# One layer per batch formed on the chip for the last nine batches, and the last block's second half in one group of eight

## The chip, the cores and the metric

The kernel runs on one core of a Trainium2 chip. The metric is device time in microseconds (us), the median of several runs. The engines are TensorE (PE, matrix products; PEld its weight loads), VectorE (DVE), ScalarE (ACT), GpSimd (POOL) and SyncE (SP), which here only issues DMAs. Each engine works through its own instructions in order and waits for others by semaphores.

## The reference

`x` is 16 batches of 512 tokens of 512 features. Four layers are applied, each added to its input. What the change touches is the last layer, and the end of the third, whose sums over time feed it:

```python
x = x + L0(x, cond)      # gated Haar transform
x = x + L1(x)            # recurrence: h = tanh(x_t @ Wx + b + h @ Wh)
# L2: f, i = sigmoid(x @ Wf.T + bf), sigmoid(x @ Wi.T + bi); c = x @ Wh.T + bh
f, i = f / (f + i + eps), i / (f + i + eps)
logc = cumsum(log(f + eps), time)
hidden = cumsum(exp(logc[-1] - pad(logc)[:-1]) * i * c, time) + exp(logc) * cond
x = x + hidden
# L3: xw = gelu(layernorm(cond) @ w1 + b1) @ w2 + b2
x_a, x_b = split(xw)     # each [16, 512, 8], rank 8, one pair per batch
layer = base_layer[None] + einsum('bdr,bkr->bdk', x_a, x_b)
out = x + einsum('btc,bco->bto', x, layer)
```

## The kernel before

**Tiling.** The 512 features are four chunks of 128 partitions. Time is cut into 16 blocks of 32 steps; in blocks 0 to 15 TensorE runs the recurrence step by step and fills the rest of each step with the products of the gates of the block before. Per block and chunk the information (`nst`, spilled to `n_d`) and the state without it (`xt`, spilled to `x2_d`) leave for memory.

**The last block** has its gates after the recurrence. Its work on VectorE (`shares_of`: sum, reciprocal, share; `later` and `decay_half`: suffix scans and a decay scan; `following` and `last_info`: block totals and the last information scan), ScalarE (`forget_half`, `total_half`) and GpSimd (`forget_product`, `add_half`, `later_share`) is done by groups of batches, `group`: batches 0 to 7, then 8 to 11, then 12 to 15. The first group is done ahead of the last stage. The others are woven into it by the tables `REST_*`, which give for a slot k = 4 b + m (batch b, chunk m) the chunk and group to be worked on: group 1 at slots 8 to 23, group 2 at slots 24 to 39.

**The last stage** goes batch by batch, b = 0 to 15, four chunks each.
- SyncE loads `n` and `x` of batch b + 2 in halves (`load`), the rank-8 factors of batch b + 1 (`load_factor`, four DMAs into `xbt`), and stores the outputs of b - 1 (`store`). Ahead of batches 8 and 12 it spills the group's last 32 steps (`spill_half`, eight DMAs) and waits until they have landed.
- VectorE (`hidden`, L1734 and L1737) multiplies `n` by the decay to the end of the sequence and adds it to `x`. Its queue goes on to the `REST_*` items of that slot.
- ScalarE (`x3_high`, L1055) rounds the result to its high part, GpSimd (`x3_low`, L1308) subtracts to get the low part.
- TensorE (`chunk_products`, L791) computes, per chunk, for four quarters of 128 tokens, high x base high, low x base high, high x base low: 48 products of 512 columns per batch, into five PSUM banks in rotation (`obank`: four `bank`s and `spare`). Doubling the input (x + x layer) is done by adding the identity to the base.
- The rank-8 part does not go through the layer: `factor_products` (L773) forms x x_a per batch in `recb`, ScalarE and GpSimd split it (`y_high`, `y_low`), and eight `rank products` (L830: four with 16 rows, four with 8, one row group of 32 for each quarter) multiply it by x_b at the batch's end. For b up to 3 (`JOINED`) the factor products of a batch stand ahead of its own last chunk; from batch 4 on they stand behind the rank products of the batch before, and wait for all four of its sums.
- ScalarE (`put_out`, L1080) scales each quarter into an output buffer, all four after the rank products; the order on ScalarE is chunks 0 and 1 of batch b, four outputs of b - 1, chunks 2 and 3.

All orders are written out by hand; each engine's queue is the order of the calls.

Of the kernel before, what the change touches and what calls it, by code (L numbers as in the profile page):

```python
# [14 lines left out]
PAIR = 2 * RANK  # L15
EPS2 = 1e-8
# [113 lines left out]
def build(nc, a, out):  # L130
    with ExitStack() as ctx:  # L131
# [12 lines left out]
        xs_d = nc.dram_tensor("xs_d", [B, 2, RANK, D], F32, kind="Internal").ap()  # L144

        ident, twice = sb("ident", [P, P]), sb("twice", [P, P])
        condT = sb("condT", [P, C, PADB])
        xt = [sb(f"xt{q}", [P, C, TOK]) for q in range(XT)]
# [76 lines left out]
        braw = late1[:]  # L225
        xbraw, xbh, xbl = (xt[1][:, n, :] for n in range(3))
# [9 lines left out]
        pz2, restart2 = own[:, 2, 0:B // 4 * SEG], own[:, 3, 0:B // 4 * SEG]  # L236
        cand = xt[(NBLK - 2) % XT]
        group = [slice(0, HALF), slice(HALF, HALF + B // 4), slice(HALF + B // 4, B)]
# [5 lines left out]
        xbs = [xbt[:, q, :] for q in range(2)]  # L244
# [4 lines left out]
        def suffix_of(m, h):  # L249
            n = group[h].stop - group[h].start  # L250
            return sfx[:, m, group[h], :] if m < 2 else own[:, m, B // 4 * SEG:(B // 4 + n) * SEG].rearrange("p (b t) -> p b t", t=SEG)

        def quarter(b, t):
            return obank[(NT * b + t) % len(obank)]
# [17 lines left out]
        s_S, s_t, s_vs, s_F, s_pp, s_rr, s_ci, s_V, s_cr, s_gp, s_x6, s_lowp, s_e3, s_e3h, s_e3l = (  # L272
            sem("u_" + s) for s in "s_S s_t s_vs s_F s_pp s_rr s_ci s_V s_cr s_gp s_x6 s_lowp s_e3 s_e3h s_e3l".split())
        l_z = sem("l_z")
        d_xar, d_xb, d_xs, d_base, s_xat, s_xah, s_xal, s_xbh, s_xbl, s_b2, s_bh, s_bl = (
            sem("b_" + s) for s in "d_xar d_xb d_xs d_base s_xat s_xah s_xal s_xbh s_xbl s_b2 s_bh s_bl".split())
# [24 lines left out]
        def scanned(m, h):  # L301

            return 4 * C * (NBLK - 1) + rank(m, h) + (m + 1 if h == 0 else C)

        def final(m, h):

            return C * (NBLK - 1) + rank(m, h)

# [8 lines left out]
        def _(sp):  # L317
# [42 lines left out]
            def factors_out(g):  # L360
                sp.wait_ge(s_lr, g + 1)
                for e in range(C):
                    src, d0 = lr[g % 2][e * PADB:e * PADB + B], (g % 2 * C + e) * (D // RANK)
                    dst = xa_d.rearrange("r b d -> b r d") if g < 2 else xb_d
                    sp.dma_start(dst[:, :, d0:d0 + D // RANK], src).then_inc(d_lr[g % 2], 16)

# [55 lines left out]
            for j in range(1, NBLK):  # L422
                if j == NBLK - 3:
                    for e in range(2):
                        sp.wait_ge(d_lr[e], 16 * C * 2)
# [1530 lines left out]
```

## Time and profile before

| | us |
|---|---|
| Median of 3 runs | 1358.27 (1358.06 to 1359.37) |
| The profiled execution, its own time | 1357.41 |
| Its span in the trace | 1355.3 |
| TensorE busy | 1332.3 (98%) |
| VectorE busy | 1015.8 (75%) |
| ScalarE busy | 834.7 (62%) |
| GpSimd busy | 861.7 (64%) |

Some 2 us lie around the span. The granted TensorE clock was 0.996 of full speed over the span. The recurrence ends at about 1104 us, the last block's gates run to about 1150 us, and the rest is the last stage. A row of the trace gives the start from the span's beginning and the duration; the end of a TensorE instruction is modelled, so distances between starts are the better measure there.

### The profile page before, as it was taken

The page shows a single profiled execution, that of the slowest core. Times are in us where ns is not written, and L with a number is a line of the kernel's source. Part 1 is how long each engine was busy: PE and PEld are TensorE (multiplying, and loading weights), DVE is VectorE, ACT ScalarE, POOL GpSimd, SP SyncE. Part 2 cuts the span into 40 slices and gives each one's busy share as a digit, 9 for nine tenths or more (in the row PEclk, how much of TensorE's full clock was granted, in tenths as well). Part 3 has the DMA queues.
Part 4 walks back from the last instruction along what each step waited for, and adds up shares of the span by engine and source line. Part 5 has one row for each costly group of instructions (what it writes and reads, how often), then busy time and mean ns, then how long its engine had stood idle before and what let it go on. Part 6 is the DMA issues. An engine that isn't in the chain of part 4 may idle for free. (4 is left out here: it accounts for less than half of the span.)

```text
span 1355.3 us, 51743 instructions
## 1 busy us (share of the span) xinstructions
PE 1332.3 (98%) x21239; PEld 897.5 (66%) x21239; DVE 1015.8 (75%) x2766; ACT 834.7 (62%) x2801; POOL 861.7 (64%) x827
## 2 busy tenths in 40 slices
PE   8999999999999999999999999999999998999998
PEld 6656666666666666666666666666666654777776
DVE  5756888777777777777777777777767789887551
ACT  4488576767666666666666666666666653435332
POOL 3255767676767676767676767676777674464442
PEclk9999999999999999999999999999999999999999
DMA  9771040404040405050504050514040554878782
GB/s 371 289 258 38 3 80 18 80 19 80 18 81 18 85 13 89 14 90 11 87 11 88 10 88 11 88 35 72 11 65 10 97 104 90 278 263 269 244 294 107
DMA packets 304299, 134.76 MB, mean 99 GB/s; under 512 B 273073, under 2 KB 275249, under 8 KB 300866
## 3 DMA queue, kind: packets, MB, share of 16 engines
q1 hardware_dynamic: 303600, 131.10, 38.1%
q8 instruction: 168, 2.75, 0.9%
q14 instruction: 65, 0.53, 0.2%
q10 hardware_dynamic: 466, 0.38, 0.1%
HBM read 80.07 MB, written 51.38 MB: 97 GB/s over the span
## 5 line engine op out<-in xcount | busy, mean ns | idle before, releaser
L853 ACT ACTIVATE hs<-pre 128x64 f16<-128x64 f32 x512 | 131.2, 256 | 349.3 <-DVE pre L1674 342.7
L1685 DVE TENSOR_TENSOR hs<-konst,hs 128x64 f16<-128x64 f32 x512 | 114.1, 223 | 172.7 <-ACT konst L854 170.7
L543 PEld LDWEIGHTS aux<-hs,scanS 128*128 128x128 f16 x4096 | 138.3, 96 | 68.4 <-ACT konst L854 5.8
L543 PEld LDWEIGHTS recb<-hs,scanS 128*128 128x128 f16 x4080 | 137.6, 96 | 68.7 <-ACT konst L854 9.7
L1169 POOL TENSOR_TENSOR stage<-stage,gates 128x256 f32<-128x256 f32 x120 | 84.7, 727 | 117.0 <-DVE stage L1461 117.0
L543 PE MATMUL aux<-hs,scanS 128*128 128x16 f16 x4096 | 140.3, 169 | 3.5 <-ACT konst L854 2.0
L554 PE MATMUL aux<-hs,scanS 128*128 128x32 f16 x4096 | 141.1, 176 | 0.0
L543 PE MATMUL recb<-hs,scanS 128*128 128x16 f16 x4080 | 139.9, 169 | 1.3 <-ACT hs L853 1.1
L554 PE MATMUL recb<-hs,scanS 128*128 128x32 f16 x4080 | 140.6, 176 | 0.0
L1308 POOL TENSOR_TENSOR x3l<-xt,x3h 128x512 fp32r<-128x512 f32 (+1 forms) x64 | 78.4, 1243 | 83.7 <-ACT x3h L1055 83.7
L858 ACT ACTIVATE hbuf<-pre 128x64 f32<-128x64 f32 x512 | 122.6, 239 | 0.0
L554 PEld LDWEIGHTS aux<-hs,scanS 128*128 128x128 f16 x4096 | 120.5, 96 | 0.0
L554 PEld LDWEIGHTS recb<-hs,scanS 128*128 128x128 f16 x4080 | 120.0, 96 | 0.1
L1461 DVE RECIPROCAL stage<-stage 128x64 f32<-128x64 f32 x240 | 114.2, 516 | 0.0
L1161 POOL TENSOR_TENSOR xt<-xt,hbuf 128x512 f32<-128x512 f32 x64 | 97.3, 1521 | 25.7 <-DVE ratio L1430 17.6
L1522 DVE TENSOR_TENSOR_SCAN sfx<-gst,inv,spare 128x132 f32<-128x132 f32 x240 | 108.0, 452 | 0.0
L854 ACT ACTIVATE konst<-pre 128x64 f32<-128x64 f32 x512 | 107.0, 209 | 0.0
L1159 POOL TENSOR_SCALAR hbuf<-hbuf,sup 128x512 f32<-128x512 f32 (+1 forms) x60 | 95.9, 1598 | 16.3 <-ACT hbuf L858 16.3
L1674 DVE TENSOR_REDUCE pre<-aux 128x64 f32<-128x128 f32 x256 | 72.8, 284 | 41.5 <-PE aux L554 38.1
L1142 POOL TENSOR_TENSOR x1l<-xt,x1h 128x512 f16<-128x512 f32 x56 | 64.3, 1160 | 59.7 <-ACT x1h L864 59.7
L1674 DVE TENSOR_REDUCE pre<-recb 128x64 f32<-128x128 f32 x255 | 72.3, 283 | 24.9 <-PE recb L554 21.0
L598 PE MATMUL bank<-x2l,wc_h 128*128 128x512 f16 x240 | 90.8, 378 | 0.0
(311 smaller groups left out, 3708.4 us busy)
## 6 DMA issues: line engine op xcount, KB each, us to landing
xt<-in_x SPq DMA_DIRECT2D x64, 256.0 KB, 4.0
out<-scanS SPq DMA_DIRECT2D x63, 256.0 KB, 2.7
n_d<-nst SPq DMA_DIRECT2D x60, 256.0 KB, 4.1
x_d<-xt SPq DMA_DIRECT2D x60, 256.0 KB, 4.8
xt<-x_d SPq DMA_DIRECT2D x28, 512.0 KB, 6.5
stage<-in_w SPq DMA_DIRECT2D x11, 1024.0 KB, 7.2
xw<-n_d SPq DMA_DIRECT2D x14, 512.0 KB, 6.0
late<-n_d SPq DMA_DIRECT2D x14, 512.0 KB, 6.3
```

The costliest lines, as they stand in the source:

```text
L543: nc.tensor.matmul(sums[t % 2][:, m, 0, :], wh_lo[:, k, m * P:(m + 1) * P], hs[:, k, 0, :], start=False, stop=False, skip_group_check=True)
L554: last = nc.tensor.matmul(sums[t % 2][:, m].rearrange("p a b -> p (a b)"), wh_hi[:, k, m * P:(m + 1) * P], hs[:, k].rearrange("p a b -> p ...
L598: last = nc.tensor.matmul(to[:], w[:, k, m * P:(m + 1) * P], act[:, k, :], start=(e == 0), stop=(e == GM - 1))
L853: nc.scalar.activation(hs[:, :, 0, :], pre[t % 2][:], ACT.Tanh, scale=unscale).then_inc(s_h, 1)
L854: nc.scalar.activation(hps, pre[t % 2][:], ACT.Tanh, scale=unscale).then_inc(s_h, 1)
L858: nc.scalar.activation(hbuf[:, t % (RING * OCT)], pre[t % 2][:], ACT.Tanh, scale=unscale).then_inc(s_hb, 1)
L1159: nc.gpsimd.tensor_scalar(steps, steps, sup[:, C + j:C + j + 1], None, ALU.mult).then_inc(s_hx, 1)
L1161: last = nc.gpsimd.tensor_tensor(xs, xs, hbuf[:, r:r + hi].rearrange("p t c b -> p c b t"), ALU.add)
L1461: nc.vector.reciprocal(piece, piece).then_inc(s_r, 1)
L1522: nc.vector.tensor_tensor_scan(dst, src, restart[:, ::-1], inv[:, C - 1:C], ALU.mult, ALU.add).then_inc(s_S, 1)
L1674: nc.vector.tensor_reduce(pre[t % 2][:], sums[t % 2].rearrange("p c a b -> p c b a"), axis=AX.X, op=ALU.add).then_inc(s_pre, 1)
L1685: nc.vector.tensor_tensor(hs[:, :, 1, :], hps, hs[:, :, 0, :], ALU.subtract).then_inc(s_hs, 1)
```

## The change

**Whole layers.** For batches 7 to 15 (`WHOLE` = 7) the full layer, base plus x_a x_b, is formed on the chip, once per batch, and the batch's 48 products use it in place of the base. Per layer there are four small products of 24 rows (the high x high, low x high, high x low parts of the factors, `TRIPLE`), one per chunk, in two pairs (`layer_products`), into `spare` and `recb`; VectorE adds the base to each (`layer_sum`), ScalarE rounds it (`layer_high`), GpSimd subtracts (`layer_low`). The pairs of batch b + 1 stand in batch b, the first behind chunk 0, the second behind the first quarter of chunks 2 and 3. Those of batch 7 stand in batch 6 behind chunks 0 and 2. Batches 7 to 15 have no factor products, no `y` and no rank products. Two layers exist at a time, one in the base's place, one in `xtr`, which lies over the buffers of blocks 14 and 15 and is free once the second half's spills have landed.

**Order inside a batch.** From batch 7 on chunks 2 and 3 are computed quarter by quarter (`last_chunks`), so each quarter ends at its own time. Outputs use four banks from batch 5 on. ScalarE's order has the layer pieces between the outputs.

**Factors.** Left factors are kept by batch too (`xr_d`, `xas_d`), and `load_factor` has eight DMAs for b of 7 and more. The base is loaded in block 14 instead of 13, into another buffer.

**One group of eight.** `group` is now batches 0 to 7 and 8 to 15; the `REST_*` tables have one group at slots 8 to 23 and nothing at 24 to 39. There is one set of spills, ahead of batch 8.

The diff, cut to its core:

```diff
 def rest_at(first, gap=2):
-    return {FIRST_REST + 16 * e + first + gap * m: (m, e + 1) for e in range(2) for m in range(C)}
+    return {FIRST_REST + first + gap * m: (m, 1) for m in range(C)}
...
-        group = [slice(0, HALF), slice(HALF, HALF + B // 4), slice(HALF + B // 4, B)]
+        group = [slice(0, HALF), slice(HALF, B)]
...
         def quarter(b, t):
-            return obank[(NT * b + t) % len(obank)]
+            return obank[(NT * b + t) % len(obank)] if NT * b < len(bank) * len(obank) else bank[t]
...
             def load_factor(b):
                 q = b % 2
-                if b >= 2:
+                if b >= WHOLE + 2:
+                    sp.wait_ge(s_L, part_of(b - 2, C))
+                elif b >= 2:
                     sp.wait_ge(s_op, NT * (b - 1))
...
+                for t in range(NT if b >= WHOLE else 0):
+                    sp.dma_start(xas[q][t * PADB:t * PADB + TRIPLE].bitcast(F32),
+                                 xas_d[b].rearrange("n r d -> (n r) d")[:, t * P:(t + 1) * P]).then_inc(d_xbs[q], 16)
...
                 if b >= 1:
-                    if b + 1 < B and b >= 1:
+                    if b + 1 < WHOLE + 2:
                         load_factor(b + 1)
+                    if WHOLE <= b < B - 2:
+                        load_factor(b + 2)
                     for t in range(NT):
                         store(b - 1, t)
...
-                if b + 3 in (HALF, HALF + B // 4):
+                if b + 3 == HALF:
                     for m in range(C):
-                        spill_half("n", m, 1 if b + 3 == HALF else 2)
-                        spill_half("x", m, 1 if b + 3 == HALF else 2)
+                        spill_half("n", m, 1)
+                        spill_half("x", m, 1)
...
+            def bank_emptied(b, t):
+                if NT * b + t == len(bank):
...
+                else:
+                    pe.wait_ge(s_o, NT * b + t - (len(bank) if b < len(obank) + 1 else NT - 1))
...
+            def last_chunks(b):
+                for m in range(C // 2, C):
+                    chunk_ready(b, m)
+                for t in range(NT):
+                    if t == 1 and b + 1 < B:
+                        layer_products(b + 1, 1)
+                    for m in range(C // 2, C):
+                        last = quarter_products(b, m, t)
...
+            def layer_products(b, r):
+                if r == 0:
+                    pe.wait_ge(d_xbs[b % 2], factors_in(b))
+                    if b == WHOLE:
+                        pe.wait_ge(s_yf, WHOLE)
+                        pe.wait_ge(s_o, len(bank) * len(obank))
+                if b > WHOLE or r:
+                    pe.wait_ge(s_L, part_of(b, 2 * r))
+                for e in range(2):
+                    c = 2 * r + e
+                    rows = slice(c * PADB, c * PADB + TRIPLE)
+                    nc.tensor.matmul(lbank[e][:], xas[b % 2][rows], xbs[b % 2][rows], start=True, stop=True,
+                                     tile_position=(c * PADB, 0)).then_inc(s_D, 1)
...
+            for b in range(WHOLE):
...
+                    for m in range(C - 1):
+                        chunk_products(b, m)
+                        if b == WHOLE - 1 and m < 3 and m != 1:
+                            layer_products(WHOLE, m // 2)
...
+            for b in range(WHOLE, B):
+                chunk_products(b, 0)
+                if b + 1 < B:
+                    layer_products(b + 1, 0)
+                chunk_products(b, 1)
+                last_chunks(b)
...
+            for b in range(WHOLE, B):
+                x3_high(C * b)
+                layer_high(b, 0)
+                layer_high(b, 1)
+                x3_high(C * b + 1)
+                x3_high(C * b + 2)
+                put_out(b - 1, 0)
+                layer_high(b, 2)
+                layer_high(b, 3)
+                put_out(b - 1, 1)
+                put_out(b - 1, 2)
+                x3_high(C * b + 3)
+                put_out(b - 1, 3)
...
+            def layer_sum(b, m):
+                n = part_of(b, m)
+                dve.wait_ge(s_D, n + 1)
+                if n >= 2:
+                    dve.wait_ge(s_Ll, n - 1)
...
+                nc.vector.tensor_tensor(formed[m % 2], lbank[m % 2][:], braw[:, m, :], ALU.add).then_inc(s_L, 1)
...
+            for b in range(WHOLE, B):
+                hidden(C * b)
+                layer_sum(b, 0)
+                layer_sum(b, 1)
+                hidden(C * b + 1)
+                hidden(C * b + 2)
+                layer_sum(b, 2)
+                layer_sum(b, 3)
+                hidden(C * b + 3)
```

The line numbers of the changed kernel differ, so its rows are shown apart. First VectorE at slot 8, the first of the `REST_*` items. Before (L1776, L1781, L1785 are sum, reciprocal and share):

```order
L1734 TENSOR_TENSOR aux<-xw,konst 128x512
L1737 TENSOR_TENSOR xt<-xt,aux 128x512
L1776 SCALAR_TENSOR_TENSOR gates<-gates 128x128
L1781 RECIPROCAL gates<-gates 128x128
L1785 TENSOR_TENSOR gates<-gates 128x128
L1734 TENSOR_TENSOR aux<-xw,konst 128x512
L1737 TENSOR_TENSOR xt<-xt,aux 128x512
```

and now:

```order
L1865 TENSOR_TENSOR aux<-xw,konst 128x512
L1868 TENSOR_TENSOR xt<-xt,aux 128x512
L1907 SCALAR_TENSOR_TENSOR gates<-gates 128x256
L1912 RECIPROCAL gates<-gates 128x256
L1916 TENSOR_TENSOR gates<-gates 128x256
L1865 TENSOR_TENSOR aux<-xw,konst 128x512
L1868 TENSOR_TENSOR xt<-xt,aux 128x512
```

The same instructions stand at the same place, with 256 columns for 128.

Second, SyncE's queue around the spills ahead of batch 8: `xt<-x_d` is the load of batch 7, `n_d` and `x_d` the spills, `xbt<-xs_d` and `ys<-xas_d` the factors of batch 7, `out` the outputs of batch 5. Before:

```order
L478 DMA xt<-x_d 128x1024 x2
L339 DMA n_d<-nst 128x4x32
L339 DMA x_d<-xt 128x4x32
L339 DMA n_d<-nst 128x4x32
L339 DMA x_d<-xt 128x4x32
L339 DMA n_d<-nst 128x4x32
L339 DMA x_d<-xt 128x4x32
L339 DMA n_d<-nst 128x4x32
L339 DMA x_d<-xt 128x4x32
L487 DMA xbt<-xs_d 16x512 x4
L491 DMA out<-scanS 128x512 x4
```

and now:

```order
L503 DMA xt<-x_d 128x1024 x2
L361 DMA n_d<-nst 128x8x32
L361 DMA x_d<-xt 128x8x32
L361 DMA n_d<-nst 128x8x32
L361 DMA x_d<-xt 128x8x32
L361 DMA n_d<-nst 128x8x32
L361 DMA x_d<-xt 128x8x32
L361 DMA n_d<-nst 128x8x32
L361 DMA x_d<-xt 128x8x32
L514 DMA xbt<-xs_d 24x512 x4
L516 DMA ys<-xas_d 24x128 x4
L521 DMA out<-scanS 128x512 x4
```

The spills have eight batches in each piece for four, and the factors are eight DMAs for four.

Third, TensorE. Before, at the end of batch 14 (L830 rank products, L773 factor products of batch 15):

```order
L791 MATMUL spare<-wx_lo,x3h 128x512
L830 MATMUL bank<-xbt,ys 128x512 x3
L830 MATMUL spare<-xbt,ys 128x512
L830 MATMUL bank<-xbt,ys 128x512 x3
L830 MATMUL spare<-xbt,ys 128x512
L773 MATMUL recb<-xt,xa 16x128 x16
L791 MATMUL bank<-wx_hi,x3h 128x512
L791 MATMUL bank<-wx_hi,x3l 128x512
```

and now, at the second pair of layer 15 in the middle of batch 14 (L866):

```order
L816 MATMUL bank<-wx_hi,x3l 128x512
L816 MATMUL bank<-wx_lo,x3h 128x512
L866 MATMUL spare<-xbt,ys 128x512
L866 MATMUL recb<-xbt,ys 128x512
L816 MATMUL bank<-wx_hi,x3h 128x512
L816 MATMUL bank<-wx_hi,x3l 128x512
L816 MATMUL bank<-wx_lo,x3h 128x512
```

The seam between batches is gone, and a pair of small products lies inside one.

## Rows read from the trace of the kernel before

**Rows 1.** Stretches: time, busy us of PE, PEld, DVE, ACT, POOL; clock, DMA, GB/s.

```profile
1298.00:1311.00 13.00, 13.00 (x94) 10.08 (x92) 7.07 (x12) 4.82 (x10) 5.47 (x5) 1.00 0.80 274
```

**Rows 2.** Waits of TensorE, 1152 us to the end: total, times, longest.

```profile
PE recb L773 <- DVE xt L1737: 0.7, 1, 0.7
```

**Rows 3.** TensorE in order of time: start, us, line, tiles, shapes, count.

```profile
1297.85 0.39 PE L791 MATMUL bank<-wx_lo,x3h 128*128 128x512 f32 x1
...
1298.17 0.50 PE L830 MATMUL bank<-xbt,ys 16*128 16x512 f32 x3
...
1298.84 1.07 PE L773 MATMUL recb<-xt,xa 128*16 128x128 f32 x32
...
1299.84 0.50 PE L791 MATMUL bank<-wx_hi,x3h 128*128 128x512 f32 x1
...
1300.64 0.40 PE L791 MATMUL spare<-wx_hi,x3h 128*128 128x512 f32 x1
...
1310.95 0.72 PE L830 MATMUL bank<-xbt,ys 16*128 16x512 f32 x3
```

**Rows 4.** VectorE in order of time, same columns.

```profile
1121.18 0.86 DVE L1803 TENSOR_TENSOR_SCAN sfx<-gst,inv,spare 128x132 f32<-128x132 f32 x2
...
1122.88 0.84 DVE L1803 TENSOR_TENSOR_SCAN sfx<-gst,inv,spare 128x132 f32<-128x132 f32 x2
...
1129.83 0.40 DVE L1776 SCALAR_TENSOR_TENSOR xw<-x1h,x1l 128x256 f32<-128x256 f32 x1
...
1132.39 0.94 DVE L1823 TENSOR_TENSOR_SCAN left<-left,fresh 128x128 f32<-128x128 f32 x1
...
1141.22 0.69 DVE L1840 TENSOR_TENSOR_SCAN nst<-gates,konst 128x256 f32<-128x256 f32 x1
...
1177.05 0.28 DVE L1776 SCALAR_TENSOR_TENSOR xw<-x1h,x1l 128x128 f32<-128x128 f32 x1
...
1178.57 0.69 DVE L1734 TENSOR_TENSOR aux<-late,konst 128x512 f32<-128x512 f32 x1
...
1190.41 0.49 DVE L1803 TENSOR_TENSOR_SCAN xw<-gst,inv,xw 128x132 f32<-128x132 f32 x1
...
1191.46 0.67 DVE L1734 TENSOR_TENSOR aux<-xw,konst 128x512 f32<-128x512 f32 x1
...
1195.44 0.42 DVE L1840 TENSOR_TENSOR_SCAN nst<-gates,konst 128x128 f32<-128x128 f32 x1
```

**Rows 5.** Waits of VectorE, 1168 to 1197 us.

```profile
DVE sfx L1803 <- ACT gst L923: 0.9, 1, 0.9
DVE left L1823 <- ACT left L931: 0.7, 2, 0.5
DVE xt L1737 <- DMA xt<-x_d: 0.6, 1, 0.6
```

**Rows 6.** VectorE in order of time: one product, twice.

```profile
1193.80 1.34 DVE L1831 TENSOR_TENSOR konst<-xt,gates 128x128 f32<-128x128 f32 x1
...
1245.48 0.48 DVE L1831 TENSOR_TENSOR konst<-xt,gates 128x128 f32<-128x128 f32 x1
```

**Rows 7.** SyncE's queue in order of time: a spill, batch 7's factors.

```profile
1215.47 0.42 SPq L339 DMA_DIRECT2D n_d<-nst  x1
...
1224.01 1.89 SPq L487 DMA_DIRECT2D xbt<-xs_d  x4
```

**Rows 8.** DMAs issued 1205 to 1235 us: count, KB, us to landing.

```profile
xbt<-xs_d SPq DMA_DIRECT2D x8, 32.0 KB, 1.8
```

**Rows 9.** TensorE in order of time: the factor products ahead of batch 6.

```profile
1222.20 1.07 PE L773 MATMUL recb<-xt,xa 128*16 128x128 f32 x32
```

**Rows 10.** ScalarE in order of time: the outputs of batch 11.

```profile
1298.93 0.69 ACT L1080 ACTIVATE scanS<-spare,itok 128x512 f32<-128x512 f32 x1 [7.17 <-PE bank L830]
1299.52 1.83 ACT L1080 ACTIVATE scanS<-bank,itok 128x512 f32<-128x512 f32 x3
```

**Rows 11.** VectorE in order of time: its last two outputs.

```profile
1350.06 1.41 DVE L1907 TENSOR_SCALAR scanS<-bank,itok 128x512 f32<-128x512 f32 x2 [22.82 <-PE bank L830]
```

More of the change, by code:

```diff
@@ L15 @@
 PAIR = 2 * RANK
+TRIPLE = 3 * RANK
+WHOLE = 7
 EPS2 = 1e-8
@@ L243, in build @@
         yf = [xar[:, q * P:(q + 1) * P] for q in range(2)]
-        xbs = [xbt[:, q, :] for q in range(2)]
+        xbs, xas = [xbt[:, q, :] for q in range(2)], [ys[:, q, 2 * P:3 * P] for q in range(2)]
+        layer = [whole, (xtr[0][:], xtr[(NBLK - 2) % XT][:])]
+        formed = [own[:, e, :] for e in range(2)]
+        lbank = [spare, recb]
         yp = [recb[:, 0:P], turned]
@@ L301, in scanned, with factors_in, before_whole, part_of @@
         def scanned(m, h):
-            return 4 * C * (NBLK - 1) + rank(m, h) + (m + 1 if h == 0 else C)
+            return 4 * C * (NBLK - 1) + 2 * rank(m, h)
         def final(m, h):
             return C * (NBLK - 1) + rank(m, h)
+        def factors_in(b):
+            return 16 * NT * sum(1 if e < WHOLE else 2 for e in range(b % 2, b + 1, 2))
+        def before_whole(b):
+            return C * WHOLE + (C - 1) * (b - WHOLE)
+        def part_of(b, m):
+            return C * (b - WHOLE) + m
         def loaded(eng, kind, k):
@@ L776, in factor_products, with layer_of, quarter_products @@
                     last.then_inc(s_yp, 1)
-            def chunk_products(b, m):
-                q = b % 2
+            def layer_of(b):
+                return (bhi, blo) if b < WHOLE else layer[(b - WHOLE + 1) % 2]
+            def quarter_products(b, m, t):
+                q, tok, (high, low) = b % 2, slice(t * P, (t + 1) * P), layer_of(b)
+                for e, (x3, w) in enumerate(((x3hi, high), (x3lo, high), (x3hi, low))):
+                    last = nc.tensor.matmul(quarter(b, t)[:], x3[q][:, m, tok], w[:, m, :], start=(m == 0 and e == 0),
+                                            stop=(b >= WHOLE and m == C - 1 and e == 2))
+                return last
@@ L1120, in high_and_rest @@
                     total_half(*REST_TOTAL[k])
-            for b in range(1, B):
+            for b in range(1, WHOLE):
                 high_and_rest(C * b)
@@ L1369, in _, with layer_low @@
             y_low(0)
-            for k in range(C, SLOTS):
+            def layer_low(b, m):
+                pool.wait_ge(s_Lh, part_of(b, m) + 1)
+                high, low = layer[(b - WHOLE + 1) % 2]
+                nc.gpsimd.tensor_tensor(low[:, m, :], formed[m % 2], high[:, m, :].bitcast(F32), ALU.subtract).then_inc(s_Ll, 1)
+            for k in range(C, C * WHOLE):
                 x3_low(k)
@@ L1721, in later_blocks @@
             def later_blocks(b, first, end):
-                dve.wait_ge(s_F, rank(end - 1, next(h for h in range(3) if b < group[h].stop)))
+                dve.wait_ge(s_F, rank(end - 1, next(h for h in range(2) if b < group[h].stop)))
                 nc.vector.tensor_copy(ahead[b % 2][:, first:end, :], left[:, first:end, b, :]).then_inc(s_lf, 1)
```

149 lines of the change are left out of this document (95 added, 54 removed).

## The prediction

> **What bounds the kernel now.** Read first the table of stretches, then the waits, then the order of time. I call "batch b" the stretch in which TensorE computes the 512 tokens of batch b in the last stage; it runs from about 1150 us to the end. In one such stretch TensorE is busy all the time at the full granted clock, while VectorE is busy 7.07 of 13 us, ScalarE 4.82 and GpSimd 5.47, and the DMA engines 0.80 of it [rows 1]. From 1152 us to the end TensorE waits for another engine only once, 0.7 us, for VectorE's sums of batch 4 [rows 2]. So before the change the last stage costs what TensorE issues. A batch takes 12.77 us (the round of rank products at 1298.17 and the next at 1310.95) [rows 3]. What the change adds to other engines counts only where it uses up their lead over TensorE; that lead, stage by stage, is what I look for.
>
> **Removed from TensorE.** Between the last base product of batch 11 (start 1297.85) and the fourth start after it (1300.64) lie the two rounds of rank products, the factor products of the next batch and the restart of the chain [rows 3]. That is 2.79 us in the place of four of a batch's 48 spacings; the other 44 share 12.77 - 2.79 us, 0.227 each. So the extras cost 2.79 - 4 x 0.227 = 1.88 us. Batches 7 to 15 lose their rank products and their factor products: 9 x 1.88 = -16.9 us.
>
> **Added on TensorE.** Each of these nine layers is formed by four small products in two pairs, put between base products (the pairs of batch 7 stand in batch 6). No row shows a lone pair. The nearest is one round of rank products: 0.32 us from the last base product to it (0.09 over a spacing), 0.335 for the round (two rounds take 1298.17 to 1298.84), and the three spacings after the restart (1299.84 to 1300.64) are longer by 0.12 together [rows 3]. A pair then costs 0.09 + 0.335 + 0.12, 0.55 us. From below it is 0.3 (only the round, nothing for the seams); from above 0.77, if the two matmuls of a pair run one after the other. I take 0.55, since the rows of one round start together: 18 x 0.55 = +9.9 us (5.4 to 13.9).
>
> The Trainium skill, page "TensorE: Matmul & The Clock Gate", section "Part 3: Packing small matmuls — row/col tiling", has small matmuls run together when each sits in another group of 32 rows, as the two of a pair do. The trace agrees: three rank products share the start 1298.17 [rows 3]. By that rule the pair costs one round, not two.
>
> **VectorE in batches 2 to 5.** This is the part that the words of the change hide. The last block's second half was done in two groups of four batches, the first among chunks 8 to 23, the second among 24 to 39. Now all eight batches go among chunks 8 to 23. The same number of instructions in that stretch is twice as wide. The sum, reciprocal and share of one chunk take 1.52 us start to start at 128 columns (1177.05 to 1178.57) and 2.56 at 256 (1129.83 to 1132.39), +1.04. The scans take 1.05 (1190.41 to 1191.46) and, with the second suffix scan that a group of eight needs, 1.70 (1121.18 to 1122.88), +0.65. The last scan of the info step goes from 0.42 to 0.69, +0.27 [rows 4]. TensorE needs all four sums of batch 4 (chunk 19) at the end of batch 3, because the factor products of batch 4 stand there, and it already waits 0.7 us for them [rows 2]. Before that point stand four share steps, three scan steps and two info steps: 4 x 1.04 + 3 x 0.65 + 2 x 0.27 = 6.7 us. Between 1168 and 1197 us VectorE itself waits 0.9 us for ScalarE's shifted gates, 0.7 for its totals and 0.6 for a load [rows 5]; a later VectorE finds these ready, so 2.2 us are absorbed. The rest, +4.5 us, has no cover, because the lead at this point is zero. One more scan step and two info steps before chunk 23 (+1.2) meet a lead of about the same size. I take +4.5. The bounds are 2 and 7: single VectorE instructions here vary with what GpSimd does at the time (the same product takes 1.34 us or 0.48) [rows 6], and some nine of them are hit in this stretch. After chunk 23 VectorE has less to do than before, which gives nothing, since TensorE did not wait there.
>
> **The factors of layer 7 come late.** SyncE's queue sends the eight spills of the second half, then the factors of batch 7, then the outputs of batch 5. Before, the spills began at 1215.47, and the factors went out from 1224.01, four DMAs in 1.9 us [rows 7], landing 1.8 us after issue [rows 8]. They were wanted by the rank products at the end of batch 7, most of two batches later, so the place in the queue cost nothing. Now the first pair of layer 7 stands behind the first chunk of batch 6. Batch 6 began at 1223.2, 1.0 us behind the start of its factor products at 1222.20 [rows 3, 9]; the pair is reached 12 x 0.227 = 2.7 us later, at 1225.9 on the old clock. The factors are now eight DMAs, at 0.47 us each: the last is issued at about 1227.3 and lands at 1229.1, which alone is +3.2 us of TensorE idle. The spills ahead of them carry twice the data. They took 8.5 us for half a megabyte, mostly behind loads of 2 MB; I add 2.5 us, between nothing and 5. So +5.5 us, bounds 1.5 (issue at once behind batch 5) and 8. The delay of batch 4 moves both sides together and changes nothing here. Behind the waiting pair stand the other 36 base products of batch 6, and nobody else has work to lend.
>
> **Output banks.** From batch 5 on the outputs rotate over four banks instead of five, since the fifth holds half a layer. At batch 7 the factor products (1 us) no longer lie between rank products and the next batch. ScalarE starts to empty the first bank 0.76 us after the first round begins (1298.93 against 1298.17) and needs about 0.6 for each (1.83 for three) [rows 3, 10]; TensorE would begin batch 7 0.67 after the round, and waits about 0.85. ScalarE now puts two layer pieces between the first and second output, which holds TensorE 1.0 more, and the fourth output 0.4. Batch 8's factors, queued behind the end of batch 6 in eight DMAs, add 0.2. Together +2.5 us (1 to 4). From batch 8 on each bank is finished at its own time, quarter by quarter, and ScalarE is ahead.
>
> **The steady batches 8 to 15.** TensorE needs 48 x 0.227 + 2 x 0.55 = 12.0 us. VectorE adds four sums like the product at 1178.57 (0.69) [rows 4] to at most 7.07: under 10. ScalarE adds four casts, each no longer than an output (0.69) [rows 10], to 4.82: 7.6. GpSimd adds four subtractions like the four that fill its 5.47 now, so at most 10.9 of 12.0 [rows 1]. The chain of a layer's second half is: pair at 7.4 us into the batch before, then sum, cast and subtraction of two pieces and the subtraction of the last chunk, through by 7.4 + 0.3 + 0.7 + 0.7 + 3 x 1.4 = 13.3; it is used at 12.0 + 6.0 = 18. I count no wait.
>
> **Ends.** The last output is one quarter instead of four at once: VectorE's two end operations took 1.41 us [rows 11]; now one stands there, -0.7. Eight more small writes at the start, a cast more on ScalarE and a subtraction more on GpSimd in block 15 lie beside steps in which both have idle time: +0.2 at most. The earlier base load moves from block 13 to block 14, still well ahead of its use.
>
> **Sum.** -16.9 + 9.9 + 4.5 + 5.5 + 2.5 - 0.7 + 0.2 = +5.0 us on the profiled 1357.4, so 1362.4. The median before is 0.9 above that execution, so I forecast 1363.3.
>
> **Rivals.** (a) Neither of the two waits appears: VectorE makes up its backlog, for instance because its collisions with GpSimd fall differently, and the factors arrive by 2.7 us into batch 6. Then the sum is +5.0 - 10.0 = -5.0, so 1358.3 - 5.0 = 1353.3: faster. For it speaks that rings may drain sooner when TensorE and the outputs are late; against it that the pair needs the factors 1.5 us before eight DMAs can land even with no spill ahead. It decides at 5 us for both waits together. (b) One of the two is absent or half as large: -4.5 to -5.5, 1358 to 1359, no change. (c) The steady batches do not run at 12.0. GpSimd has about 1 us left per batch, and the DMA engines, 0.80 busy before [rows 1], must bring the same loads in less time. If the sums on VectorE block GpSimd or are blocked by it, by the 0.86 between 1.34 and 0.48 [rows 6], and one such delay per batch reaches TensorE: 0.9 us x 8 = +7, 1370.
>
> The Trainium skill, page "SBUF — State Buffer", section "Who interferes with whom", says that a VectorE instruction with two SBUF inputs is locked out for the whole of a GpSimd instruction that reads SBUF, and one with at most one SBUF input is not. The two times of the same two-input product fit that [rows 6]. The sums that form the layer read one input from PSUM, so by that rule (c) would not come: 0 instead of +7.
>
> **How the numbers follow.** Forecast, both waits: 0.58, 1359.5 to 1368. (a) 0.10. (b) 0.17. (c) 0.15. The range of 8 in 10 takes in (b), the forecast and the lower part of (c): 1356 to 1369. A run can tell 0.2%, 2.7 us, from no change: faster is below 1355.6, slower above 1361.0. Faster: (a) and a sliver of (b), 0.11. Same: most of (b) and the low edge of the forecast, 0.16. Slower: 0.73.
>
> **What would show it.** In the waits of TensorE: one for VectorE's sum (the factor products) of 4 to 6 us at the end of batch 3; one for a DMA of the factors of 3 to 8 us about 2.7 us into batch 6; waits for ScalarE's outputs of 1 us at the start of batch 7; then none. The distance between batches 8 to 15 is 12.0 us. VectorE's reciprocals in batches 2 to 5 have 256 columns and 1.75 us. I am wrong if the first wait is under 2 us, if the factors' DMAs go out before the spills' backlog has drained, or if the distance of the late batches is above 12.3.

## The result, and the profile after

| | before | after |
|---|---|---|
| Median, us | 1358.16 (4 runs, 1358.03 to 1359.37) | 1375.49 (4 runs, 1375.12 to 1377.05) |
| The profiled execution, its own time | 1357.41 | 1377.05 |
| Its span | 1355.3 | 1375.1 |
| Granted clock over the span | 0.996 | 0.986 |

The ratio is 1.0124, with a 95% interval from 1.0111 to 1.0137: slower by 17.3 us, where +5 was forecast. The two profiled executions lie 0.8 us below their median and 1.6 above it, so their spans are 19.8 us apart, and it is these 19.8 that the traces can explain. The way to the cause is to lay the two traces side by side at a few fixed points. TensorE's order of time gives them: the first factor products of batch 0, and the round of rank products that closes each batch. In the changed kernel L805 are the factor products, L896 the rank products, L816 the base products and L866 the pairs that form a layer. TensorE after, in order of time:

```profile
1158.33 1.91 PE L805 MATMUL recb<-xt,xa 128*16 128x128 f32 x32 [4.60 <-DVE xt L1891]
...
1203.85 0.50 PE L896 MATMUL bank<-xbt,ys 16*128 16x512 f32 x2
...
1226.27 0.50 PE L896 MATMUL bank<-xbt,ys 16*128 16x512 f32 x3
...
1239.04 0.74 PE L896 MATMUL bank<-xbt,ys 16*128 16x512 f32 x8
...
1258.93 0.74 PE L896 MATMUL bank<-xbt,ys 16*128 16x512 f32 x8
...
1278.01 0.50 PE L866 MATMUL spare<-xbt,ys 24*128 24x512 f32 x1
...
1290.23 0.50 PE L866 MATMUL spare<-xbt,ys 24*128 24x512 f32 x1
```

TensorE before, at some of the same points:

```profile
1150.08 1.80 PE L773 MATMUL recb<-xt,xa 128*16 128x128 f32 x32 [4.63 <-DVE xt L1760]
...
1195.09 0.50 PE L830 MATMUL bank<-xbt,ys 16*128 16x512 f32 x2
...
1208.75 0.50 PE L830 MATMUL bank<-xbt,ys 16*128 16x512 f32 x3
...
1234.30 0.49 PE L830 MATMUL spare<-xbt,ys 16*128 16x512 f32 x1
```

Taking differences, piece by piece, in us:

| piece | before | after | difference |
|---|---|---|---|
| start to the first factor products of batch 0 | 1150.08 | 1158.33 | +8.25 |
| from there to the rank products of batch 0 | 5.53 | 6.02 | +0.5 |
| batches 1 to 3 | 39.48 | 39.50 | 0 |
| batch 4 | 13.66 | 22.42 | +8.8 |
| batch 5 | 12.78 | 12.77 | 0 |
| batch 6 | 12.77 | 19.89 | +7.1 |
| batches 7 to 15 and the end | 121.0 | 116.2 | -4.8 |

Four numbers carry the result: +8.25 before the last stage begins, +8.8 and +7.1 at two single places, and a gain of 4.8 at the end. The waits of TensorE after, from 1152 us on (total, times, longest), put names to the two places; the second row, 4.6 us at batch 0, was there before too:

```profile
PE recb L805 <- DVE xt L1868: 6.6, 3, 3.6
PE recb L805 <- DVE xt L1891: 4.6, 1, 4.6
PE spare L866 <- DMA ys<-xas_d: 4.1, 1, 4.1
PE bank L816 <- ACT scanS L1182: 1.4, 2, 0.9
```

The first answers to [rows 2], where it was 0.7. But 6.6 - 0.7 = 5.9 us of wait do not make +8.8, and 4.1 us and two pairs do not make +7.1. What is missing stands behind the waits. TensorE after, at the end of batch 3, and at the first pair of layer 7, 12 products into batch 6:

```profile
1209.59 0.63 PE L805 MATMUL recb<-xt,xa 128*16 128x128 f32 x8 [3.57 <-DVE xt L1868]
...
1212.62 0.63 PE L805 MATMUL recb<-xt,xa 128*16 128x128 f32 x8 [2.40 <-DVE xt L1868]
1213.18 0.80 PE L816 MATMUL bank<-wx_hi,x3h 128*128 128x512 f32 x1
1213.78 0.63 PE L816 MATMUL bank<-wx_hi,x3l 128*128 128x512 f32 x1
...
1217.79 0.39 PE L816 MATMUL spare<-wx_lo,x3h 128*128 128x512 f32 x1
1218.02 0.39 PE L816 MATMUL bank<-wx_hi,x3h 128*128 128x512 f32 x1
...
1247.86 0.53 PE L866 MATMUL spare<-xbt,ys 24*128 24x512 f32 x1 [4.13 <-DMA ys<-xas_d]
```

After the wait the products start 0.43 us apart, from about 1218 on 0.23 again. In the stretches the mean granted clock is 0.64 there, so for part of it the level was the lower one, 1.2 GHz for 2.4 (from 1213 to 1217 us alone it was 0.50):

```profile
1208.00:1221.00 13.00, 9.01 (x42) 6.62 (x43) 12.08 (x24) 4.67 (x11) 7.57 (x9) 0.64 0.69 233
1247.00:1260.00 13.00, 11.81 (x48) 8.39 (x48) 7.57 (x13) 2.77 (x5) 5.04 (x4) 0.87 0.81 283
```

What is left of the two differences is 8.76 - 5.95 = 2.8 us in batch 4 and 7.1 - 4.1 - 1.3 (two pairs at 0.66) = 1.7 us in batch 6. In batch 4, 2.2 us of it lie behind the last wait: from there to the rank products it took 13.65 us (1212.62 to 1226.27), before 11.45 (1197.30 to 1208.75). The other 0.6 lies among the factor products between the waits, which were slower and were also started anew after each wait.

The +8.25 has two parts. When the first factors are written, at 57 us, the changed kernel is already 1.85 us behind (57.40 for 55.55 in the rows below). That is ahead of any new write, and within what varies from one execution to the next: in the thirteen other profiled executions this point was reached between 55.55 and 57.53. The larger part begins there, in block 0 of the recurrence. SyncE sends the left and right factors out (`factors_out`) between loads of the weights `w2` (`unit`). SyncE's queue before (L365 writes, L351 loads of w2):

```profile
55.55 3.04 SPq L365 DMA_DIRECT2D xa_d<-gates  x4
58.64 0.43 SPq L351 DMA_DIRECT2D stage<-in_w  x1
```

and after (L387 and L389 writes, L373 loads; the rows left out are six writes between):

```profile
57.40 0.71 SPq L387 DMA_DIRECT2D xr_d<-gates  x1
58.15 1.73 SPq L389 DMA_DIRECT2D xa_d<-gates  x1
...
63.63 0.43 SPq L373 DMA_DIRECT2D stage<-in_w  x1
```

Four writes took 3.1 us, eight took 6.2, and the next load of w2 went out at 63.6 instead of 58.6. For w2 TensorE had already waited in the kernel before (33 to 125 us; L610 is the product that takes it):

```profile
PE bank L610 <- DMA stage<-in_w: 1.4, 2, 1.0
```

The stretches (columns as in [rows 1]) show the price. Before:

```profile
57.00:64.00 7.00, 7.00 (x151) 4.96 (x151) 4.59 (x18) 2.26 (x10) 0.00 (x0) 1.00 0.69 233
64.00:71.00 7.00, 7.00 (x129) 4.36 (x129) 4.40 (x17) 5.95 (x18) 3.73 (x3) 1.00 0.93 384
```

After:

```profile
57.00:64.00 7.00, 7.00 (x138) 4.44 (x135) 4.97 (x16) 2.78 (x10) 0.00 (x0) 1.00 0.21 35
64.00:71.00 7.00, 4.21 (x79) 2.65 (x78) 2.51 (x15) 2.23 (x8) 1.47 (x1) 0.97 0.94 348
```

While SyncE issues small writes, the DMA engines are 0.21 busy and move 35 GB/s instead of 233; in the next stretch TensorE works 4.21 of 7 us. In the Trainium skill, page "Perfetto Trace Analysis", section "What 'DMA-bound' means", a kernel can be bound by the sequencer that issues DMAs and not by the engines that carry them. These rows are that case: 0.21 busy engines behind a full queue.

The loads of x for a later block, before and after, stand 72.96 and 78.94 us behind the first write:

```profile
128.51 1.76 SPq L323 DMA_DIRECT2D xt<-in_x  x4
...
136.34 1.76 SPq L345 DMA_DIRECT2D xt<-in_x  x4
```

So 6.0 of the 8.25 us arise between the first write and 136 us, 1.85 before it and 0.4 later.

VectorE's steps were as wide and as long as forecast. VectorE after, at chunk 14:

```profile
1192.82 1.75 DVE L1912 RECIPROCAL xw<-xw 128x256 f32<-128x256 f32 x1
1194.61 1.43 DVE L1916 TENSOR_TENSOR x1l<-x1l,xw 128x256 f32<-128x256 f32 x1
```

The reciprocal is the 1.75 us forecast. The share behind it takes 1.43 us here and 0.42 for the chunk before (at 1185.94): the spread that [rows 6] had shown.

### The profile page after: what moved, and what is told of

Same layout as the page of the kernel before. It is cut to its first block and busy times, and to the rows that moved or that the text cites. A ratio compares the mean times of both kernels' runs of the same rounds, so it can differ in the third digit from the quotient of the medians.

```text
span 1375.1 us, 51170 instructions
## 1 busy us (share of the span) xinstructions
PE 1337.7 (97%) x20915; PEld 895.9 (65%) x20915; DVE 1028.7 (75%) x2766; ACT 855.3 (62%) x2808; POOL 904.3 (66%) x843
```

## The experiments

The kernel before was run again beside each group of experiments, with medians between 1358.2 and 1359.6, so I compare each kernel's distance from the kernel before that ran beside it.

| kernel | median, us | before beside it | distance |
|---|---|---|---|
| the changed kernel | 1375.5 | 1358.2 | +17.3 |
| e1 early writes out | 1367.4 | 1358.5 | +8.9 |
| e2 early writes alone | 1364.9 | 1358.5 | +6.4 |
| e3 group alone | 1368.9 | 1358.5 | +10.3 |
| e4 idle alone | 1366.5 | 1358.5 | +8.0 |
| e5 factor products ahead | 1369.0 | 1359.3 | +9.7 |
| e6 pairs later | 1368.1 | 1359.3 | +8.8 |
| e7 combined | 1366.7 | 1359.3 | +7.4 |
| e8 combined, spread | 1363.8 | 1359.3 | +4.5 |
| e9 own factor buffers | 1362.9 | 1359.6 | +3.3 |
| e10 spread and own | 1356.7 | 1359.6 | -2.9 |
| e11 cures, no layers | 1361.1 | 1359.4 | +1.7 |
| e12 short idle | 1361.3 | 1359.4 | +1.9 |

The first factor products of batch 0 started between 1149.7 and 1153.6 in the twelve profiled executions without the early writes, so the early part alone varies by up to 4 us from one execution to another.

**e1: the early writes out of the changed kernel.** The rest of the change is kept.

```diff
-                    dst = xr_d if g < 2 else xb_d
+                    dst = xa_d.rearrange("r b d -> b r d") if g < 2 else xb_d
                     sp.dma_start(dst[:, :, d0:d0 + D // RANK], src).then_inc(d_lr[g % 2], 16)
-                    if g < 2:
-                        sp.dma_start(xa_d.rearrange("r b d -> b r d")[:, :, d0:d0 + D // RANK], src).then_inc(d_lr[g % 2], 16)
...
-                    sp.dma_start(xaraw, xr_d.rearrange("b r d -> (b r) d")).then_inc(d_xb, 16)
+                    sp.dma_start(xaraw, xa_d.rearrange("r b d -> b r d")).then_inc(d_xb, 16)
```

> The changed kernel without the eight early writes of left factors by batch (xr_d); the later step reads them by batch out of xa_d, with a rearranged access. Theory A (the queue): in the changed kernel the factors' writes in block 0 doubled SyncE's time for them, the w2 loads behind them came late, and everything after is 8.3 us later; then this kernel's first factor products of batch 0 start at about 1150 to 1152 instead of 1158.3, and the time falls by 6 to 8 us, to 1367.5 to 1369.5. Theory B (the prediction on record, at most 0.2 us for them; the 8.3 us come from elsewhere, such as other addresses of tiles or the lower granted clock in the first 100 us): within 1 us of 1375.5.

It fell from +17.3 to +8.9; the first factor products of batch 0 started at 1150.80. Theory A holds, and theory B falls. The other waits stayed: 6.9 us for VectorE, 3.9 for the factors, 1.4 for ScalarE.

**e2: the same writes alone, in the kernel before.**

```diff
-                    dst = xa_d.rearrange("r b d -> b r d") if g < 2 else xb_d
+                    dst = xr_d if g < 2 else xb_d
                     sp.dma_start(dst[:, :, d0:d0 + D // RANK], src).then_inc(d_lr[g % 2], 16)
+                    if g < 2:
+                        sp.dma_start(xa_d.rearrange("r b d -> b r d")[:, :, d0:d0 + D // RANK], src).then_inc(d_lr[g % 2], 16)
```

> The kernel before, with nothing changed but the eight extra early writes, whose data nobody reads. Theory A: the whole cost is in this one edit, so 1358.2 + 6 to 8 = 1364 to 1366.5, with TensorE's waits for the w2 tiles in block 0 growing from 1.4 to about 5 us. Theory B: 1358 to 1359.

+6.4, interval 1.0029 to 1.0063: one edit that carries unread data costs that. Its waits of TensorE between 33 and 125 us (L612 is the product that takes w2), in the kernel before 1.4 us in all:

```profile
PE bank L612 <- DMA stage<-in_w: 3.6, 2, 2.7
PE bank L612 <- DMA gates<-in_w: 1.5, 1, 1.5
```

The stretch behind the writes shows TensorE's idle time again:

```profile
57.00:64.00 7.00, 7.00 (x145) 4.69 (x138) 4.66 (x18) 2.96 (x11) 0.00 (x0) 1.00 0.35 56
64.00:71.00 7.00, 4.29 (x61) 2.54 (x57) 2.56 (x13) 2.84 (x9) 1.47 (x1) 0.85 0.97 404
```

The waits grew by 3.7 us, the time by 6.4; from the first write to the loads of x it took 5.3 us more than before (56.25 to 134.52). The rest of it, in the recurrence's own chain and a clock of 0.85 to 0.93 up to 95 us, was not taken apart. The two runs show that the eight writes cause the delay; that they do it through their place in the queue is read from the rows, as no run kept them and moved them elsewhere.

**e3: the group of eight alone.** No whole layers, five banks, no early writes.

```diff
-WHOLE = 7
+WHOLE = 16
...
-            return obank[(NT * b + t) % len(obank)] if NT * b < len(bank) * len(obank) else bank[t]
+            return obank[(NT * b + t) % len(obank)]
```

> The group of eight alone: the changed kernel with no whole layers (WHOLE = 16, five banks in rotation as before) and without the early writes. The theory on record says that the wider group costs VectorE's backlog and nothing else, +4.5 (2 to 7), so 1362.7. Theory C: the wait is 5.9 us more than before and TensorE's clock is then granted at half for some 4 us of work, which costs 2.8 us beside the wait: +8.7, so 1366.9, with one wait for VectorE at the factor products of batch 4 of 6 to 7 us and a clock near 0.65 in the 13 us behind it.

+10.3. In the profiled execution batch 4, from round to round, took 22.09 us (1197.70 to 1219.79) for 13.66: +8.4, of which the waits are 6.2. Its span is 11.0 us above that of the kernel before; 2.8 of this is its early part (1152.89). TensorE of this kernel at the last wait:

```profile
1206.46 0.62 PE L803 MATMUL recb<-xt,xa 128*16 128x128 f32 x8 [2.62 <-DVE xt L1866]
```

So the words "in one group of eight" cost 8.4 us in batch 4 by themselves. Theory C holds there (8.7); the size on record (4.5) does not. The median lies 1.6 us further from the kernel before than theory C had it, and with four executions between 1365.4 and 1370.0 that stays open.

**e4 and e12: an idle time alone, long and short.** One wait in the kernel before, ahead of the base products of batch 9 (e12 waits for `s_o`, `NT * b`, instead):

```diff
+                    if b == 9:
+                        pe.wait_ge(d_out[NT - 1], 16 * b)
```

> The kernel before, with one idle time put into TensorE's queue: ahead of the base products of batch 9 it waits until the last output of batch 8 has landed. Nothing else is changed. How long the wait is, the trace shows; I expect 3 to 5 us. Theory C (an idle TensorE is granted half its clock for a while afterwards): the time grows by the wait and 1.5 to 2 us more, and the products behind it start 0.43 us apart for some 8 of them. Theory D (a wait costs its own length): the time grows by the wait alone, and the products keep 0.227.

> The kernel before, with a shorter idle time at the same place as in e4_idle_alone: ahead of the base products of batch 9 TensorE waits until all four outputs of batch 8 have been taken from their banks, some 1.6 us. If any idle time brings the lower clock (as in e4, 1.65 us beside a wait of 5.3), the time grows by 1.6 + 1 to 1.7 = 2.6 to 3.3. If an idle time this short leaves the clock alone, as behind the waits of 0.9 and 0.6 us at batch 7 in two of the kernels, it grows by the wait alone, 1.6, and the products behind it keep their 0.227.

TensorE of e4, where the wait was 5.33, longer than the 3 to 5 expected:

```profile
1267.14 0.80 PE L791 MATMUL bank<-wx_hi,x3h 128*128 128x512 f32 x1 [5.33 <-DMA out<-scanS]
1267.73 0.63 PE L791 MATMUL bank<-wx_hi,x3l 128*128 128x512 f32 x1
```

and of e12, where it was 1.50:

```profile
1266.08 0.64 PE L791 MATMUL bank<-wx_hi,x3h 128*128 128x512 f32 x1 [1.50 <-ACT scanS L1082]
1266.51 0.63 PE L791 MATMUL bank<-wx_hi,x3l 128*128 128x512 f32 x1
```

In e4 that batch took 19.75 us for 12.77: 5.33 of wait and 1.65 of slower products. In e12 it took 15.95: 1.50 and 1.68. Theory D falls: a wait costs its own length and up to some 1.7 us more, and a short one can cost more than twice itself. It doesn't always: in the profiled executions of e1 and e9 the waits of 0.9 and 0.6 us at batch 7 left the clock at full, in those of the changed kernel and of e5 it fell there (the way from the rank products of batch 6 to the next pair took 6.86 us in the changed kernel, in e1 5.69). A wait of 2.17 us in e7 was followed by products 0.23 us apart:

```profile
1199.63 0.50 PE L814 MATMUL bank<-wx_hi,x3h 128*128 128x512 f32 x1 [2.17 <-ACT scanS L1182]
```

So the length of a wait does not decide by itself whether the clock falls. And the median of e12 is +1.9, with an interval of 1.0002 to 1.0021 (0.3 to 2.9 us), between the wait alone and wait and clock together. In the Trainium skill, page "TensorE: Matmul & The Clock Gate", section "HAM oscillation — how this bites in real kernels", a wait for data between bursts of products lets the next burst start at the lower clock. The rows of e4 agree.

**e5: factor products of batches 4 and 5 ahead of their last chunk.** `JOINED = 5` for 3, on top of e1.

> On top of the kernel without the early writes (1367.4): the factor products of batches 4 and 5 also stand ahead of their own last chunk (JOINED = 5), so TensorE has the chunks 0 to 2 of batch 4 to work on before it needs VectorE's fourth sum. Theory E (only the place at which all four sums are wanted makes the backlog a wait; the sums themselves come 3 to 4 us apart, near the 2.7 us of a chunk): of the 6.9 us of waits some 2 to 3 stay, split between the third chunk of batch 4 and the start of batch 5, short enough that the clock holds: -5.5 to -7.5, 1360 to 1362. Theory F (VectorE is the bound of batches 2 to 5 wherever TensorE asks): the whole 6.9 us come back as waits for the products' inputs, and only the clock's 2.6 us can be saved: 1365 to 1367.

Neither theory: +9.7, no gain over e1 (+8.9), though VectorE's waits were gone (batch 4 took 13.3 us for 22.1). The 8.8 us saved came back in two places. Batch 5 took 16.8 us for 12.8: at its start TensorE waited for an output of batch 4 on ScalarE, and slower products followed.

```profile
1212.68 0.68 PE L814 MATMUL bank<-wx_hi,x3h 128*128 128x512 f32 x1 [1.50 <-ACT scanS L1180]
```

Batch 6 took 24.2 us for e1's 19.7, at the first pair of layer 7. TensorE's wait there:

```profile
PE spare L864 <- DMA ys<-xas_d: 7.6, 1, 7.6
```

The wait for the factors was 7.6 us instead of 3.9, and the pair started at 1238.26, in e1 at 1239.14. SyncE's own waits of e5 between 1212 and 1245 us say why (L500 is the wait of the load of x for factor products):

```profile
SPq L500 <- PE recb L803: 5.9, 1, 5.9
```

The load of x of batch 7 waits until the factor products of batch 5 have read their buffer. I had moved these back by three chunks, and behind that load stand the eight spills and then the factors: the spills began at 1224.0, in e1 at 1224.5, though TensorE was far ahead of e1.

**e6: the pairs of layer 7 later.** Behind chunks 2 and 3 of batch 6, on top of e1.

```diff
-                        if b == WHOLE - 1 and m < 3 and m != 1:
-                            layer_products(WHOLE, m // 2)
+                    if b == WHOLE - 1:
+                        layer_products(WHOLE, 0)
...
                     chunk_products(b, C - 1)
+                    if b == WHOLE - 1:
+                        layer_products(WHOLE, 1)
```

> On top of the kernel without the early writes (1367.4): the two pairs of layer 7 stand behind chunk 2 and behind chunk 3 of batch 6, 5.4 us later, instead of behind chunks 0 and 2. Theory G (only the early place in batch 6 makes the factors late): the wait of 3.9 us for the factors' DMA is gone, and with it 1.6 us of slower products: 1361.5 to 1363.5. Theory H (the layer itself is then late in batch 7, through sum, cast and subtraction): 3 to 5 us come back as a wait for the layer's low parts at the start of batch 7: 1365 to 1368.

+8.8: no gain either. The wait in batch 6 was gone, and a wait of 2.2 us for the factors of batch 8 stood in batch 7, one for outputs grew from 0.9 to 1.8. Theory H had the right sign for the wrong reason: not the layer was late but the next set of factors.

**e7 and e8: these cures together, without and with a wider spread.** e7 is e1 with both edits and three outputs of batch 6 put ahead of the layer pieces 2 and 3 on ScalarE. e8 spreads the second half's steps over slots 8 to 26:

```diff
-def rest_at(first, gap=2):
+def rest_at(first, gap=3):
```

> Without the early writes, with the factor products of batches 4 and 5 ahead of their last chunk, with the pairs of layer 7 later, and with three outputs of batch 6 ahead of the layer pieces 2 and 3 on ScalarE. If the costs are separate, they add up: 1367.4 - 6.5 - 5 - 0.6 = 1355.3 (1353.5 to 1358), under the kernel before. If idle time saved at one place comes back at the next (VectorE's backlog goes on into batch 6, or the spills are later), 1358 to 1361.

> The kernel e7_combined with the last block's second half spread wider: one step every three chunks instead of every two (slots 8 to 26 instead of 8 to 23), so VectorE has about 9 of the same steps ahead of batch 4's sums for 11. Theory C says that what is left of the wait for VectorE (2 to 3 us) falls by at least 2 us: 1353 to 1355. The rival: the spills end some 3 us later, and the factors of batch 7, behind them, are late even for the later place of the pairs: a wait of 1 to 4 us there, 1355 to 1359.

e7: +7.4, 1366.7, far above 1355.3 and also above the rival's 1361; the sum of separate costs failed. It waited twice for factors, 2.3 us in batch 6 and 4.4 in batch 7, and 2.2 us for an output in batch 4. e8: +4.5, 1363.8, above both of its forecasts too; batch 4 took 13.2 us, but the factors of batch 8 still came 4.9 us late. Both point at one thing: factors that share two buffers with the batches before must be loaded in the middle of SyncE's fullest stretch.

**e9: own buffers for the layers' factors, loaded in batches 1 and 2.** On top of e1; the pairs stand where the change put them.

```diff
+        with ExitStack() as early:
+            xbw, xaw = (early.enter_context(nc.sbuf_tensor(s, [P, 2, D], F32R)) for s in ("xbw", "xaw"))
         x2h, x2l = sb("x2h", [P, C, TOK], F16), sb("x2l", [P, C, TOK], F16)
...
-                    if b + 1 < WHOLE + 2:
+                    if b + 1 < WHOLE:
                         load_factor(b + 1)
+                    if b in (1, 2):
+                        load_factor(WHOLE + b - 1)
```

> On top of the kernel without the early writes (1367.4): the factors of the whole layers have buffers of their own, where x2h and x2l were, and those of layers 7 and 8 are loaded in batches 1 and 2, far ahead of the spills. The pairs stand where the change put them. Theory I (the wait of 3.9 us is nothing but the factors' place behind the spills in SyncE's queue): no wait for a DMA is left, and with the slower products behind it 4 to 5.5 us go: 1362 to 1363.5. Rival K (the spills hold the layer in a second way, since it is written over the buffers that they empty: its high parts wait until they have landed): TensorE then waits for VectorE's or GpSimd's layer pieces instead, at the second pair in batch 6 or at the start of batch 7, for 3 us or more: 1365 to 1368.

+3.3, 5.6 under e1. TensorE's waits from 1140 us on hold no DMA any more, while VectorE's stayed:

```profile
PE recb L809 <- DVE xt L1872: 6.6, 3, 3.6
```

Batch 6 took 14.12 us for e1's 19.69: the 3.9 us of wait and 1.6 of slower products. Theory I holds.

**e10: all cures.** e8 with the buffers of e9, and the outputs of batch 6 directly behind chunk 1 on ScalarE.

> All cures together: no early writes; second half one step every three chunks; factor products of batches 4 and 5 ahead of their last chunk; pairs of layer 7 behind chunks 2 and 3 of batch 6; factors of the layers in buffers of their own; and on ScalarE three outputs of batch 6 directly behind chunk 1 of batch 7. Compared with e8_combined_spread (1363.8), which has waits of 5.7 us for factors and 1.8 for outputs and then slower products: if these are settled, -5.7 - 1 - 2 = 1355 (1353.5 to 1357), 0.2% under the kernel before. If the layer itself is late through the spills (rival K), the waits come back in batch 7 as waits for GpSimd: 1359 to 1363.

1356.7, within the 1353.5 to 1357 expected, ratio 0.9984 (0.9972 to 0.9996): faster than the kernel before, by 2.9 us (0.5 to 3.8), and the profiled execution even had a late early part (1153.59). Its waits between 1190 and 1290 us:

```profile
PE bank L820 <- ACT scanS L1188: 2.0, 2, 1.4
PE recb L809 <- DVE xt L1879: 1.5, 2, 1.1
```

**e11: the cures without layers.** e3 with `JOINED = 5` and `gap=3`.

> What the whole layers themselves are worth: the group of eight, spread to one step every three chunks, without the early writes, factor products of batches 4 and 5 ahead of their last chunk, and no whole layers at all (WHOLE = 16, rank products in every batch, five banks). Against e10_spread_and_own (1356.7) it has nine times the 1.88 us of rank and factor products and not the 18 pairs at 0.66, the waits of 2 us for outputs at batch 7, and the quarter-wise end. Theory L (the layers are a gain of 16.9 - 11.9 - 2 + 0.7 = 3.7 us once nothing waits for them): 1360.4 (1359 to 1362). Theory M (they are worth nothing, since their products cost about what they remove): 1356 to 1358.

+1.7 (1.0003 to 1.0021). So the whole layers themselves give 1.7 + 2.9 = 4.6 us, give or take 2: theory L (3.7), and not M. With its steps spread and the factor products of batches 4 and 5 moved, the group of eight costs 1.7 us, for 10.3 in e3.

## Why the prediction was wrong, point by point

| step | forecast | measured in the profiled execution |
|---|---|---|
| seams gone, batches 7 to 15 | -16.9 | -16.9 (taken over; only its sum with the pairs is measured, 12.22 us for 12.77 per batch) |
| 18 pairs | +9.9 at 0.55 | +11.9 at 0.66 |
| VectorE at the end of batch 3 | +4.5 (2 to 7) | +5.9 of wait |
| factors of layer 7 | +5.5 (1.5 to 8) | +4.1 of wait |
| outputs at batch 7 | +2.5 (1 to 4) | +1.4 of wait, 0.5 beside it |
| slower products behind these waits | none | +5.6 (2.8, 1.7, 1.2) |
| early writes | +0.2 at most | +8.3 to batch 0, of which 6.0 from the first write to 136 us |
| the end | -0.7 | -2 |

They add up to +18.8 of the span's +19.8; 0.5 of the rest is batch 0.

**The step that failed: "Eight more small writes at the start ... lie beside steps in which both have idle time: +0.2 at most."** The idle time of ScalarE and GpSimd says nothing of DMAs that SyncE issues. The term should have been worked out like the factors' DMAs: eight more writes at the rate of the four before, 3.1 us for each set, in a queue in which a load of w2 stands directly behind them, and for w2 TensorE already waited 1.4 us. That alone gives 3 to 6 us. The row was in the trace, and I read SyncE's queue in order of time only in the last stage. e1 and e2 put the step at 8.4 and 6.4, with intervals that overlap, and the trace at 6.0. The 1.85 us that the profiled execution was behind before the first write are not its work.

**The second: every wait was priced at its own length.** e4 and e12 show 1.7 us on top for one wait; in the changed kernel it was 5.6 for three places. No term and no rival of the forecast had it. The clock of 1.00 in [rows 1] belongs to a stretch without idle time, and I carried it over to stretches with new waits.

**Right, or right but for the size.** The three waits came at the three places named, in the right order and within their bounds: VectorE's backlog at the factor products of batch 4 (+5.9, e3 shows that the group alone makes it), the factors 2.7 us into batch 6 (e9), ScalarE's outputs at batch 7. The factors' term was too large by 1.4: the spills took 10.2 us (1233.00 to 1243.22) for 8.5, +1.7 where 2.5 was added, and the eight DMAs 3.5 where 8 x 0.47 was taken. The distance of the steady batches was 12.22 (1278.01 to 1290.23) against 12.0 forecast and 12.3 as the point of failure: the matmuls of a pair do run together, since both start at 1278.01, but a pair costs (12.22 - 48 x 0.227) / 2 = 0.66, midway to the upper bound. The next product starts 0.43 us behind the pair (1278.44), where one round of rank products had taken 0.335.

```profile
1278.01 0.50 PE L866 MATMUL recb<-xbt,ys 24*128 24x512 f32 x1
```

From 1272 us on no wait is left, so rival (c) did not come; GpSimd was busy 10.9 of 13 us there:

```profile
1285.00:1298.00 13.00, 13.00 (x57) 9.87 (x56) 8.73 (x15) 8.04 (x14) 10.90 (x10) 1.00 0.87 308
```

Rivals (a) and (b) fall with the waits. The end gained more than forecast: from the last product's start to the end of the span 3.7 us (1371.40 to 1375.1), before 5.7 from the last round of rank products.

## What to carry to other kernels

Price each added DMA by the row of its neighbours in the same queue and by who waits for what stands behind it, in the whole program and not only in the stage that the change is about. Price a new wait of TensorE at its length and up to 1.7 us more (e4, e12), behind the longest one here, 7.6 us in e5, up to 2.5 (24.2 - 12.8 - 7.6 - 1.3). And where a wait is cured by moving work, look which load the moved work holds back: in e5 to e7 three cures gained almost nothing, until the factors had buffers of their own and left the queue's fullest stretch.

## What the runs showed of the hardware that was not expected

- An early write of 16 rows (eight pieces of 64 numbers each) held SyncE's queue for 0.56 to 0.59 us in most cases, while the DMA engines were 0.21 busy.
- After 1.50 us of idle time (e12) TensorE's products ran 0.43 us apart and lost 1.68 us, as much as after 5.33 us (e4, 1.65). After 0.9 and 0.6 us the clock fell in two executions and held in two; after 2.17 us in e7 it held.
- One spill of 128 rows of eight pieces of 32 took 4.56 us to issue, a later one of the same size 0.58; three loads of 512 KB had gone out just ahead of it. Why the one took so long was not tried; it is a third of the time between the first spill (1233.00) and the last of the factors' DMAs (1246.7). SyncE after:

```profile
1234.60 4.56 SPq L361 DMA_DIRECT2D n_d<-nst  x1
...
1240.53 0.58 SPq L361 DMA_DIRECT2D n_d<-nst  x1
...
1243.22 1.82 SPq L514 DMA_DIRECT2D xbt<-xs_d  x4
```
